# A graph network on one core: first norm partly inside the Taylor loop, router and ranks interleaved with the first shared block

## What was changed

The norm of tiles 0 to 11 is made in the Taylor loop: variance in its last but one unit, root at the end of that unit on ScalarE, scale and the 12 normalised tiles on VectorE at the start of the last unit. The reciprocal is split from the product, and the last add of the loop is moved behind them. norm_stage is gone as a program. Its turning, its logits and its sort are in experts_stage, with the first shared block written out and put between them; tiles 12 to 19 are normalised at the start of that program. The router's weights and the shared expert's are loaded first. The exponential of the choice weights moves from before the first shared block to between the first and the second, and the three operations behind it to after the copies of slot tiles. The scatters are paced anew, the last ones by the first output tile of the third block and no longer by the second. The wait for the copied slot tiles is put inside the routed loop. (Diff cut to its core, and its indentation shortened.)

```diff
-        def norm_stage(tag, eps=1e-5, gamma=None, beta=None, counted=0, loads=(), router=None, zeroed=()):
...
+        NORMED = 12
@@
...
                     if m >= NF:
                         act.wait_ge(p_use, (m - NF) // HG + 1)
                     act.activation(FE[:, m % NF, :], bank[m % NS][:, :], ACT.Square).then_inc(p_fa, 1)
+                if n == UNITS - 2:
+                    act.wait_ge(s_var, 1)
+                    act.activation(lnr[:, 0:NORMED], lnmv[:, 1, 0:NORMED], ACT.Sqrt).then_inc(s_nr, 1)
         @block.vector
         def _(dve):
+            st = Steps(dve, s_ln)
             def weigh(n):
                 dve.wait_ge(p_gq, n + 1)
@@
                 dve.scalar_tensor_tensor(out=T1[n % 2][:, :], in0=bank[6][:, :], scalar=vec[:, n % G2, 0:1], in1=QT[:, n % G2, cols_of(n)],
                                          op0=ALU.add, op1=ALU.mult).then_inc(p_t1, 1)
-            def divide(n):
-                b, g = n // G2, n % G2
+            def invert(n):
                 dve.wait_ge(p_ys, n + 1)
...
                 dve.reciprocal(R[:, :], Y[:, :]).then_inc(p_ch, 1)
+
+            def divide(n):
+                b, g = n // G2, n % G2
                 dve.wait_ge(p_ch, n + 1)
                 dve.wait_ge(p_use, (n + 1) * FC)
                 if b >= 2:
@@
                 if t % WT == 0:
                     dve.wait_ge(s_b, t // WT + 1)
                 dve.tensor_tensor(X[:, t, :], X[:, t, :], project_bank(t)[:, 0:C], ALU.add).then_inc(p_add, 1)
-                if t:
+                if t == NORMED:
+                    st.then(count(t - 1))
+                elif 0 < t < T - 1:
                     count(t - 1)
...
                 dve.wait_ge(p_add, t + 1)
-                dve.bn_stats(lnst[:, t, :], X[:, t, :])
+                return dve.bn_stats(lnst[:, t, :], X[:, t, :])
+
+            def normalise(tiles):
+                for t in tiles:
+                    dve.tensor_scalar(XN[:, t, :], X[:, t, :], lnmv[:, 0, t:t + 1], lnr[:, t:t + 1], ALU.subtract, ALU.mult)
...
                         if n >= 1:
+                            invert(n - 1)
                             divide(n - 1)
                         weigh(n)
-                    if n >= G2 and c % 2 == 1:
+                        if n == UNITS - 1:
+                            dve.wait_ge(s_nr, 1)
+                            row_scale(dve, st, 0, NORMED)
+                            normalise(range(NORMED))
+                    if n >= G2 and c % 2 == 1 and (n, c) < (UNITS - 1, FC - 1):
                         add((n - G2) * 2 + c // 2)
+                    if n == UNITS - 2 and c == 1:
+                        row_variance(dve, st, 0, NORMED)
+                        dve.sem_inc(s_var, 1)
+            invert(UNITS - 1)
             divide(UNITS - 1)
-            for t in range(T - WT, T):
+            for t in range(T - WT - 1, T):
                 add(t)
-            count(T - 1)
-
-        def experts_stage(held, arrived, la_weights):
+
+        def experts_stage(held, arrived, la_weights, wr, loads):
...
@@
                     sp.wait_ge(s_rc, t + 2)
                     sp.dma_start(Y_dram[ds(t * P, P), :], XS[:, t, :]).then_inc(s_ys, 16)
+            for to, what, landed in loads:
+                sp.dma_start(to, what).then_inc(landed, 16)
             sp.wait_ge(s_scat, 16 * K * T)
             for g in range(SLOTS // XG):
@@
                                base=-1, pattern=[[1, P]], channel_multiplier=-1).then_inc(s_cnt, 1)
             pool.iota(ioi[:, :], [[1, NE]], base=0, channel_multiplier=0).then_inc(s_mk, 1)
             pool.wait_ge(s_slot, 2)
-            paces = [(s_h, f + 1, 1) for f in range(4, FB)] + [(s_y, j + 2, 2) for j in range(WT)]
-            for b in range(1, EARLY):
-                paces += [(s_h, b * FB + f + 1, 1) for f in range(FB)] + [(s_y, b * WT + j + 2, 2) for j in range(WT if b == 1 else 2)]
+            paces = []
+            for b in range(EARLY):
+                if b:
+                    paces += [(s_h, b * FB + f + 1, 1) for f in range(FB) if f or b > 1]
+                for j in range(WT if b < 2 else 1):
+                    paces += [(s_half, b * WT + j + 1, 1 if b or j else 0), (s_y, b * WT + j + 2, 2 if b or j else 1)]
             turns = [(who, count) for who, count, n in paces for _ in range(n)]
             assert len(turns) == K * T
             for t in range(T):
@@
         @block.tensor
         def _(pe):
-            pe.wait_ge(s_c, 64)
-            pe.transpose(bank[7][:, 0:NX * FB], b1r[:, :], ident[0:NX * FB, 0:NX * FB]).then_inc(s_b, 1)
+            def turn(b):
+                if b * CB >= 4:
+                    pe.wait_ge(s_free1, (b + 1) * CB - 4)
+                if (b + 1) * WT > NORMED:
+                    pe.wait_ge(s_norm1, (b + 1) * WT - NORMED)
+                for h in range(CB):
+                    for k in range(WT):
+                        last = pe.transpose(first_bank(b, h)[:, k * P:(k + 1) * P], XN[:, b * WT + k, h * P:(h + 1) * P], ident[:, :])
+                    last.then_inc(s_tr1, 1)
+
+            def route(b):
+                if b == 0:
+                    pe.wait_ge(s_router, 16)
+                pe.wait_ge(s_free1, (b + 1) * CB)
+                if b >= 2:
+                    pe.wait_ge(s_lc, b - 1)
+                for k in range(WT):
+                    for c in range(CB):
+                        t = b * WT + k
+                        last = pe.matmul(bank[6 + b % 2][:, k * NE:(k + 1) * NE], XT[:, c, t * P:(t + 1) * P], wr[:, c, :], start=c == 0, stop=c == CB - 1)
+                last.then_inc(s_lg, 1)
+
+            def first_half(f):
+                for c in range(CB):
+                    last = pe.matmul(hidden_bank(f, True), w1[0][:, c, f * P:(f + 1) * P], XT[:, c, 0:W], start=c == 0, stop=c == CB - 1)
+                last.then_inc(s_h, 1)
+
+            def second_half(j):
+                for f in range(FB):
+                    last = pe.matmul(bank[2 + j][:, 0:C], hid[:, f, j * P:(j + 1) * P], w2[0][:, f, :], start=f == 0, stop=f == FB - 1)
+                    if f == FB // 2 - 1:
+                        last.then_inc(s_half, 1)
+                last.then_inc(s_y, 1)
             def shared(blocks, buf, arrived, routed_tiles=None):
@@
                 first, end = bounds(pe, e)
                 with pe.Fori(first, end) as t:
+                    for who in range(2):
+                        pe.wait_ge(s_xc[who], SLOTS // 4)
                     pe.wait_ge(s_w[buf], arrived)
                     for f in range(FB):
                         pe.wait_ge(s_rg, t * FB + (f + 1))
@@
             pe.sem_inc(s_yf, WT)
             pe.sem_inc(s_y, 1)
+            for b in range(NB - 1):
+                turn(b)
+                if b:
+                    route(b - 1)
+            pe.wait_ge(s_w[0], 32)
+            first_half(0)
+            turn(NB - 1)
+            route(NB - 2)
+            first_half(1)
+            first_half(2)
+            pe.wait_ge(s_c, 64)
+            pe.transpose(bank[3][:, 0:NX * FB], b1r[:, :], ident[0:NX * FB, 0:NX * FB]).then_inc(s_b, 1)
+            route(NB - 1)
+            pe.wait_ge(s_bt, 1)
+            for f in range(3, FB):
+                if f >= 6:
+                    pe.wait_ge(s_g, f - 5)
+                first_half(f)
             pe.wait_ge(s_cnt, 3)
-            pe.wait_ge(s_bt, 1)
             for k, m in enumerate((below, onesf)):
                 last = pe.matmul(bank[6 + k][:, 0:NE * T], m[:, :], cnt[:, :, :].rearrange("p e t -> p (e t)"), start=True, stop=True)
             last.then_inc(s_rank, 1)
-            shared((0, EARLY), 0, 32)
+            pe.wait_ge(s_g, FB)
+            for j in range(WT):
+                second_half(j)
+            shared((1, EARLY), 0, 32)
             pe.wait_ge(s_yf, WT + EARLY * WT)
+            pe.sem_inc(s_rg, 4)
+            pe.sem_inc(s_rc, 1)
+            pe.sem_inc(s_ry, 1)
             for h in range(SLOTS // 2):
                 if h % (XG // 2) == 0:
                     pe.wait_ge(s_xl[h * 2 // XG], 16)
@@
                     for c in range(CB):
                         last = pe.transpose(bank[h % XB][:, (k * CB + c) * P:(k * CB + c + 1) * P], XS[:, h * 2 + k, c * P:(c + 1) * P], ident[:, :])
                 last.then_inc(s_xt, 1)
-            for who in range(2):
-                pe.wait_ge(s_xc[who], SLOTS // 4)
             pe.wait_ge(s_slot, 2)
-            pe.sem_inc(s_rg, 4)
-            pe.sem_inc(s_rc, 1)
-            pe.sem_inc(s_ry, 1)
             with pe.Fori(0, NE // 2) as i:
                 for r, k in enumerate((1, 0)):
                     routed(i * 2 + r, k, i * 32 + (32 if k == 1 else 64))
@@
         @block.scalar
         def _(act):
+            act.wait_ge(s_var1, 1)
+            act.activation(lnr[:, NORMED:T], lnmv[:, 1, NORMED:T], ACT.Sqrt).then_inc(s_nr1, 1)
+            for b in range(NB):
+                for h in range(CB):
+                    act.wait_ge(s_tr1, b * CB + h + 1)
```

(65 more changed lines are left out.)

143 lines of the change are left out of this document (removed).

## The program it belongs to

```python
# x: [2500, 256]
xn = _layernorm(x)
x = x + graph_conv_0(xn) + taylor_attention_0(xn)      # second order Taylor attention, 8 heads of 32
x = x + _L0_ffn_ref(_layernorm(x))
...
def _L0_ffn_ref(x, Wr, W1s, b1s, W2s, b2s, W1p, b1p, W2p, b2p):
    shared = gelu(x @ W1s + b1s) @ W2s + b2s
    rw = softmax(x @ Wr)                                # 8 experts
    topw, topi = top_k(rw, 2)
    topw = topw / sum(topw)
    mask = sum(one_hot(topi, 8) * topw[..., None], axis=-2)
    h = gelu(einsum('bsd,edf->bsef', x, W1p) + b1p)
    priv = einsum('bsef,efd->bsed', h, W2p) + b2p
    return shared + einsum('bsed,bse->bsd', priv, mask)
```

## Baseline

| what | value |
|---|---|
| time, median of 3 (lowest to highest) | 1801.67 us (1796.14 to 1802.28) |
| profiled execution: its time / its span | 1801.96 us / 1800.2 us |
| granted TensorE clock, mean of the span | 0.967 |
| PE (TensorE) busy | 1665.9 us, 93% |
| DVE (VectorE) busy | 965.4 us, 54% |
| ACT (ScalarE) busy | 669.0 us, 37% |
| POOL (GpSimd) busy | 236.0 us, 13% |
| DMA | 118.88 MB, mean 66 GB/s |

### One profiled run, no edit

How to read it: one execution, slowest core, us unless ns; L and a number is a source line. 1 busy time by engine, 2 the same in 40 slices (tenths; PEclk the granted TensorE clock), 3 DMA queues, 4 the chain that set the end, 5 groups by cost and what they waited for, 6 DMA issues and landing times. The chain is left out here.

```text
span 1800.2 us, 31297 instructions
## 1 busy us (share of the span) xinstructions
PE 1665.9 (93%) x9423; PEld 1091.6 (61%) x9424; DVE 965.4 (54%) x2822; ACT 669.0 (37%) x1358; POOL 236.0 (13%) x290
## 2 busy tenths in 40 slices
PE   6889999998799999998898999999997989998988
PEld 5344556666567223333675899999864558644657
DVE  8999999996478662344501000000146864346952
ACT  3123455771034675664312343444322432101220
POOL 2000000002010006600052000000065001400103
PEclk9999999998999999999799999999997989999989
DMA  3001122228450000000515113112130002140001
GB/s 86 0 15 59 59 89 89 119 119 249 128 164 1 1 1 0 1 1 1 200 70 184 52 65 111 67 64 67 64 91 27 1 1 98 59 146 29 1 1 61
DMA packets 86412, 118.88 MB, mean 66 GB/s; under 512 B 6789, under 2 KB 72511, under 8 KB 86177
## 3 DMA queue, kind: packets, MB, share of 16 engines
q1 hardware_dynamic: 80992, 106.53, 17.6%
q0 software_dynamic: 3936, 10.37, 1.8%
q10 hardware_dynamic: 1376, 0.66, 0.1%
HBM read 70.66 MB, written 46.87 MB: 65 GB/s over the span
## 5 line engine op out<-in xcount | busy, mean ns | idle before, releaser
L814 PE MATMUL bank<-onehot_key,onehot_low 128*128 128x320 bf16 x1304 | 223.4, 301 | 20.3 <-DVE onehot_low L607 13.3
L603 DVE TENSOR_SCALAR onehot_key<-iota_keys,edge_keys 128x640 bf16<-128x640 f16 x652 | 230.6, 381 | 8.9 <-PE bank L814 4.4
L2044 ACT ACTIVATE hidden<-bank,b_cols 128x128 f32<-128x128 f32 x344 | 126.3, 367 | 178.2 <-PE bank L1971 154.6
L814 PEld LDWEIGHTS bank<-onehot_key,onehot_low 128*128 128x128 bf16 x1304 | 99.3, 98 | 133.3 <-DVE onehot_key L603 64.5
L2125 DVE TENSOR_TENSOR slot_columns<-bank,b_rows 128x256 f32 x43 | 18.3, 425 | 290.1 <-PE bank L1977 290.1
L1971 PEld LDWEIGHTS bank<-slot_columns,w 128*128 128x128 f32 x1376 | 162.7, 194 | 5.6 <-issue 3.4
L1971 PE MATMUL bank<-slot_columns,w 128*128 x1376 | 163.1, 277 | 3.2 <-issue 3.2
L1977 PE MATMUL bank<-w,hidden 128*128 128x256 f32 x688 | 155.6, 379 | 0.0
L1977 PEld LDWEIGHTS bank<-w,hidden 128*128 128x128 f32 x688 | 127.4, 190 | 15.5
L680 ACT ACTIVATE edge_low_shifted<-edge_low,window_offset 128x631 f32 x81 | 66.6, 823 | 177.7 <-DVE onehot_low L607 175.9
L1761 ACT ACTIVATE XT<-bank 128x512 f32<-128x512 f32 x160 | 84.5, 602 | 60.9 <-PE bank L1689 60.9
(11 more groups left out here) (521 smaller groups left out, 2733.3 us busy)
## 6 DMA issues: line engine op xcount, KB each, us to landing
AT_dram<-at_strip SPq DMA_DIRECT2D x20, 640.0 KB, 4.1
A_dram<-a_strips SPq DMA_DIRECT2D x20, 640.0 KB, 3.0
sg_strip<-AT_dram SPq DMA_DIRECT2D x20, 640.0 KB, 3.9
back_strip<-A_dram SPq DMA_DIRECT2D x24, 480.0 KB, 5.6
w<-in_L_ffn_W1p SPq DMA_DIRECT2D x8, 1024.0 KB, 5.2
w<-in_L_ffn_W2p SPq DMA_DIRECT2D x8, 1024.0 KB, 7.7
slot_rows<-ty_zero SPq DMA_DIRECT2D x1, 6144.0 KB, 24.0
slot_columns<-slot_rows SPq DMA_DIRECT2D x12, 512.0 KB, 9.0
```

The source lines that it names most:

```text
L603: dve.tensor_scalar(ohk[:, q, :], ioh[:, :], key[:, ds(chunk(n, offset, q), 1)], None, ALU.is_equal).then_inc(s_key[q], 1)
L814: last = pe.matmul(bank[2 * (x % 2) + h][:, 0:HB], ohl[q // 2][:, :, q % 2], ohk[:, q, h * HB:(h + 1) * HB], start=False, stop=q == Q - 1, ...
L2044: act.activation(hid[:, f, 0:P], bank[f % 4][:, 0:P], ACT.Gelu, bias=b1[:, ds((e + 1) * FB + f, 1)]).then_inc(s_rg, 1)
```

## Timing with the edit

The edit saved 1.3% of the run time.

The changed kernel takes 1773.65 us, median of 4 (1769.61 to 1775.12); the kernel before takes 1799.55 us over the 4 times taken beside it. The ratio is 0.9865, 95% interval 0.984 to 0.9889: 24 us less (20 to 29 by the interval), where 16.7 were forecast and 1777 us was the low end of the range. The profiled execution has a span of 1772.1 us and a mean granted clock of 0.977.

The account below looks back on a forecast made before the run. TensorE was taken to bound the kernel (93% of the span), with holes around the first norm. Gains of 2.9 + 3.7 + 3.9 + 3.7 + 2.5 = 16.7 us gave 1785 us, 1777 to 1794 eight times in ten.

Parts of the forecast that it names:

- The waits of TensorE, 10.5 us forecast: From the last Taylor product through norm and routing, TensorE's waits were to shrink by 2.9, 3.7 and 3.9 us.
- 2.9 for the last reciprocal: End of the Taylor loop: the reciprocal starts before the last add, so the projections start about 2.9 us earlier.
- 3.7 for the norm: At the first norm, turning starts at once after the program's start: a wait of 5.27 us becomes about 1.6.
- 3.9 for sort, count and program start: Last routing to ranks: choices sorted and counted under hidden matmuls; of 4.91 us idle about 1 stays, 3.9 saved.
- With fewer holes I count on half back, 3.7: Last routing, program start and ranks: half clock cost about 5 us there, some 2 behind; 3.7 us regained.
- 2.5 us for the earlier end of the scatters: Slot tiles: scatters end one output tile, 3.5 us, earlier, shortening the first slot wait and load-paced turning; 2.5 us.
- Two extra waits in each of 43 routed tiles should hide: Routed loop: two waits added in each of 43 tiles were to cost nothing.
- The weights at about 860 us, just as the first hidden matmul wants them: First shared block: weights load from about 852 us and land near 860, when the first hidden matmul needs them.
- The exponential hidden: Shared blocks: the exponential's table load falls under second halves; no gain or cost was priced.
- The way to the other side, half clock through the whole block: First shared block: small router matmuls with waits hold half clock, costing up to 28 us, about 1813 us; slower 0.03.
- The range: Whole kernel: 1777 to 1794 us eight times in ten, around a forecast of 1785 us.

## Afterwards

### Why the prediction was wrong

Its direction and its mechanism were right, the size was not: it had 16.7 us, and the time fell by 24 us (ratio 0.9865). The main cause of the measured gain is that TensorE waits 11 us less around the first norm and the routing and runs the rest of that stretch at a better clock (5.4 to 9.5 us), and that the first routed tile comes 6.6 us sooner after the first output matmul. From the last Taylor product to the first output matmul the traces gained 16.4 to 20.0 us where the sum had 14.2, and behind it 6.6 us where it had 2.5. Two terms were mis-sized, the clock and the slot tiles.

- **The waits of TensorE, 10.5 us forecast** (2.9 for the last reciprocal, 3.7 for the norm, 3.9 for sort, count and program start). Right: between the last Taylor product and the first output matmul TensorE is idle 14.86 us before (14.36 in a second trace) and 3.81 after, 10.6 to 11.1 us less.
- **"With fewer holes I count on half back, 3.7", of about 7 us lost to half clock.** This is the first step that failed, by the size of the loss. The busy time of the same 175 matmuls falls from 42.09 us (46.20 in the second trace) to 36.73, so the clock gave 5.4 to 9.5 us. In a run where the granted clock was 1.00 throughout they took 31.4 us (35.28 less 3.92 of useless matmuls); by that estimate the kernel before lost 10.7 to 14.8 us and not 7, and the changed one still loses 5.4. Half back was thus about right. A granted clock of 0.86 at the projections and 0.83 in the first routing stood in the profile and was left out. And the spells hang on the waits: with only the last add put back ahead of the reciprocal a wait of 3.0 us came back and the kernel lost 7.5 us in this stretch; with 4 tiles normalised early and not 12, a hole of 3.5 us cost 7.0; with all turning and routing put ahead of the hidden matmuls the stretch took 7.0 us more, 3.6 of it idle time and 3.4 of it the clock. Together they would be 21.5 us, more than the 16.4 to 20.0 gained there, so the parts can't be added.
- **2.5 us for the earlier end of the scatters.** The second step that was mis-sized: from the first output matmul to the first routed tile 6.6 us were gained. With only the old pace of the scatters exchanged for the new one, the kernel before gained 3.5 us there, one output tile, as the prediction itself had reckoned before it cut it to 2.5. The wait for the copied tiles and three semaphore increments, moved from between the turning and the routed loop, gave 1.9 us, which the prediction had at nothing; put back alone, they cost 1.9 us. The last 1.2 us is an uneven landing of the loads, which both traces of before have and both of the changed kernel lack, and which comes in others with and without the change: chance, as far as these runs show.
- **Two extra waits in each of 43 routed tiles should hide.** All but: from the second routed tile to the last it takes 0.3 us more with them inside the loop (288.4 us and not 288.1).
- **The weights at about 860 us, just as the first hidden matmul wants them.** No wait, as forecast, but not so near: they landed at 854.6 us, 3.4 us before the first hidden matmul. The order of the loads is needed: with the shared expert's weights behind the biases again TensorE waited 1.79 us and the stretch grew by 2.65.
- **The exponential hidden.** Right, and worth next to nothing: put back in front of the activations it cost 0.2 us.
- **The way to the other side, half clock through the whole block.** It did not come: one spell of about 10 us at half clock is left of three with about 27 us (37 in the second trace of before).
- **The range.** Its low end, 1777 us, was reckoned from a median of 1801.67 us over three times; over 19 later ones it is 1798.41. What the change doesn't touch differs by 9 us between two traces of the kernel before, by spells at half clock in the last stages.

The clock gave more than any single wait. The long spell at half clock (20 us in the kernel before, 24 in its second trace, 10 in the changed one) begins while TensorE turns tiles and routes, and in every trace that has it, it ended only after the first hidden matmuls. Holes filled with useless matmuls did not remove it: in the changed kernel, where idle time fell only from 3.81 to 2.31 us, it stayed where it was (41.6 us in the stretch, unchanged), and in the kernel before it began 4 us sooner and was no shorter. Four useless 128x512 matmuls between routing blocks removed it (one trace: granted clock 1.00, and the stretch 1.4 us shorter though it held 3.9 us more work). The interleaving therefore pays twice: it hides VectorE's sort, and it brings large matmuls among the small ones. The Trainium skill, page "TensorE: Matmul & The Clock Gate", section "HAM oscillation — how this bites in real kernels", puts such spells down to idle gaps of TensorE. By that rule the trace agrees for the projections (5.25 us behind a wait of 3.89, 3.72 once the wait was filled or gone) and for the longer spell behind a hole of 3.5 us; for the start of the long spell of the kernel before it does not, since TensorE had been busy for 10.49 of 10.49 us when it came on, and filling the gaps did not stop it.

### What to carry to other kernels

Where a stage turns tiles and routes with small matmuls only, put large ones of another stage among them as soon as their operands are there: with the hidden matmuls moved ahead of the third routing block the stretch shortened by another 3.2 us, and they then started just as their weights landed. With that, with unpaced scatters and the long addition moved into VectorE's idle time besides, the kernel reached 1761.07 us, 0.9784 of the time before. Price a removed wait with the clock of the rows behind it, all of them. And when executions of one kernel differ by 10 us, compare stretches of the traces and not the totals.

### What the runs showed of the hardware

GpSimd's first scatter took 6.21 us while VectorE ran its 5.48 us addition of two SBUF operands, and 1.25 us with that addition moved away. It ended 1.13 us after the addition, whether it had started 0.4 us into it (6.21 us) or 1.0 us (5.61 us, with the scatters unpaced). The Trainium skill, page "SBUF — State Buffer", section "SBUF: two separate sides", says that VectorE and GpSimd share a port pair which an operation of VectorE in a 2-port mode, or one with two SBUF inputs against an operation of GpSimd that reads SBUF, holds for the whole instruction; and in its box on the "DVE blocks DMA" trap that GpSimd, locked out of it by a 2-port operation, can't write the descriptors for its own DMAs. These numbers agree with the two taken together; the box itself names a copy and not an addition.

The granted clock at the start of the second Taylor loop differs between traces whose code up to there is the same, which costs about 3 us (149.5 us from there to the last product, or 152.4 to 152.8). In the last stages it differs between executions of one kernel: 9.5 us between the two traces of before behind the second routed tile. What decides it stays open.
